# Turn 8 of a two-attention pipeline: projection and splits moved ahead of the exps, three maxima ahead of the last sums

### What does this kernel compute?

```python
x = x + L0(x, f)      # attention, 16 heads of 16: keys x, queries f, a masked length, one self key per query
x = x + L1(x, u)      # attention, 16 heads, per batch either over 32 listed keys or dense with a bias
x = x + x @ W[cat] + b[cat]
h = relu(x @ w1[lang] + b1[lang]) @ w2[lang] + b2[lang]
x = x + layernorm(x + h) * gamma[lang] + beta[lang]

# both attentions
q, k, v = seq @ Wq + bq, seq @ Wk + bk, seq @ Wv + bv
out = softmax(q k^T * scale + bias) @ v
return out @ Wo + bo
```

### What does the change do?

The tables of turn 8 get new steps: `l0_out` alone at step 0, exps from step 1, the splits at steps 4, 5, 5 and 8. ScalarE's load of the lo keys becomes a function of its own, called at the last of the two later split steps. On TensorE the first three maxima of batch 7 are scored in phase X, just ahead of the last sum of batch 6, and left out in phase Y. The order of the fills and maxima of phase Y, turn 8, changes by a few steps.

```diff
-         "X8": {"l1_k": 1, "l0_out": 0, "l1_q": 2},
-         "Y8": {"l1_unfold1": 8, "l1_attnT": 10, "l1_out": 12, "l3_x": 21, "l1_unfold0": 7, "l1_v": 19,
-                "l3_adapt": 23, "l1_maxT": 22, "l3_hidden": 17, "l2_out": 14},
+         "X8": {"l0_out": 0, "l1_q": 1, "l1_k": 2},
+         "Y8": {"l1_unfold1": 8, "l1_attnT": 10, "l1_out": 12, "l3_x": 21, "l1_unfold0": 6, "l1_v": 19,
+                "l3_adapt": 23, "l1_maxT": 22, "l2_out": 15, "l3_hidden": 17},
...
-         "X8": {"l0_out": 2, "l1_q": 2, "l1_k": 1},
-         "Y8": {"l1_unfold0": 8, "l1_unfold1": 8, "l1_out": 12, "l1_attnT": 16, "l2_out": 14, "l3_hidden": 18,
-                "l3_x": 24, "l1_v": 22, "l3_adapt": 23, "l1_maxT": 25},
+         "X8": {"l0_out": 2, "l1_q": 1, "l1_k": 2},
+         "Y8": {"l1_unfold0": 7, "l1_unfold1": 8, "l1_out": 12, "l1_attnT": 15, "l2_out": 15, "l3_hidden": 19,
+                "l3_x": 25, "l1_v": 21, "l3_adapt": 23, "l1_maxT": 24},
...
-             "Y8": (1, 1, 4, 5, 5, 6, 7, 9, 10, 12, 13, 14, 14, 15, 15, 15)}
+             "Y8": (1, 1, 4, 5, 5, 6, 6, 9, 10, 12, 13, 15, 15, 16, 16, 16)}
...
-             "X8": (0, 1, 2, 3, 3, 3, 5, 5, 6, 6, 6, 8, 8, 9, 9, 11),
+             "X8": (1, 1, 2, 2, 3, 5, 5, 5, 5, 6, 6, 8, 8, 9, 9, 10),
...
-SUM_STEPS = {... "X8": (8, 10, 13, 14),
+SUM_STEPS = {... "X8": (7, 10, 12, 14),
-COPY_STEPS = {... "X8": (13, 18), ...}
+COPY_STEPS = {... "X8": (15, 17), ...}
-SPLITS = {... "X8": (5, 9, 13, 21)}
+SPLITS = {... "X8": (4, 5, 5, 8)}
-           ... "self_wv1": 24, ... "dense_w8": 9, ...
+           ... "self_wv1": 21, ... "dense_w8": 7, ...
+AHEAD = 3
...
+            def stack_ready(t, max_layer, per):
+                wait(pe, stack_loaded[max_layer], t.count(lambda i: 16 * per * (i - max_layer + 1)))
+
+            def last_maxima_begin(t):
+
+                stack_ready(t, 1, 2 * NTERM)
+                pe.wait_ge(row_cleared, 16)
+                for e in range(AHEAD):
+                    score_rows(t, "Y", 1, e)
...
-                        if k < len(to_max):
+                        if k < len(to_max) and not (max_layer and t.fixed and t.i == B and to_max[k] < AHEAD):
                             score_rows(t, ph, max_layer, to_max[k])
...
+                        if t.fixed and t.i == B and ph == "X" and g == NGROUP - 1:
+                            last_maxima_begin(t)
                         sum_values(t, ph, exp_layer, g)
...
                     wait(act, part_mid[layer], t.count(lambda i: i - back + 1))
                     load_terms(act, layer, 1, t.i - back, 1)
+
+            def load_lo(t, layer, back):
+
+                if keys_by_scalar(layer, batch_of(t, back)):
                     wait(act, part_lo[layer], t.count(lambda i: i - back + 1))
                     load_terms(act, layer, 2, t.i - back, 1)
...
                         if s == t.at(SPLITS, ph)[2]:
                             split_mid(t, layer, back)
+                        if s == max(t.at(SPLITS, ph)[2:]):
+                            load_lo(t, layer, back)
```

More of the change, by code:

```diff
@@ L108 @@
              "Y0": (0, 1, 2, 2, 3, 3, 4, 4, 5, 6, 8, 8, 8, 8, 9, 9),
[1 row of a table removed]
[1 row of a table added]
              "X9": (0, 0, 0, 0, 0, 0, 0, 0, 0, 0, 1, 1, 1, 2, 3, 3)}
-SUM_STEPS = {"X": (8, 10, 14, 18), "Y": (3, 5, 9, 11), "Y0": (3, 5, 8, 9), "X8": (8, 10, 13, 14),
+SUM_STEPS = {"X": (8, 10, 14, 18), "Y": (3, 5, 9, 11), "Y0": (3, 5, 8, 9), "X8": (7, 10, 12, 14),
              "X9": (4, 4, 15, 25)}
-COPY_STEPS = {"X": (18, 22), "Y": (5, 16), "Y0": (4, 21), "X8": (13, 18), "X9": (7, 19)}
+COPY_STEPS = {"X": (18, 22), "Y": (5, 16), "Y0": (4, 21), "X8": (15, 17), "X9": (7, 19)}
 SPLIT_MAX = {"X": 12, "Y": 21, "X1": 13, "Y8": 23}
-SPLITS = {"X": (6, 7, 11, 13), "Y": (6, 8, 10, 16), "Y0": (8, 11, 14, 19), "X1": (8, 9, 12, 15), "X8": (5, 9, 13, 21)}
+SPLITS = {"X": (6, 7, 11, 13), "Y": (6, 8, 10, 16), "Y0": (8, 11, 14, 19), "X1": (8, 9, 12, 15), "X8": (4, 5, 5, 8)}
 STEP_OF = {"dense_w": 9, "key_w": 9, "x_bo": 7, "max_bias": 15, "self_wv": 24, "self_w": 23, "norm": 0,
-           "norm_end": 0, "layer_norm": 22, "ln_end": 25, "self_w1": 14, "x_bo1": 7, "self_wv1": 24, "max_bias1": 21,
-           "max_bias8": 23, "dense_w8": 9, "key_w8": 8, "layer_norm8": 24, "layer_norm9": 24}
+           "norm_end": 0, "layer_norm": 22, "ln_end": 25, "self_w1": 14, "x_bo1": 7, "self_wv1": 21, "max_bias1": 21,
+           "max_bias8": 23, "dense_w8": 7, "key_w8": 8, "layer_norm8": 24, "layer_norm9": 24}
 WEIGH_LAG = 3
+AHEAD = 3
 DVE_HEADS = (0, 1, 2, 3, 7, 11)
@@ L789, in phase @@
                         per = (2 * NTERM + 1) if not max_layer else 2 * NTERM
-                        wait(pe, stack_loaded[max_layer], t.count(lambda i: 16 * per * (i - max_layer + 1)))
+                        if not (max_layer and t.fixed and t.i == B):
+                            stack_ready(t, max_layer, per)
                         if t.fixed and t.i == 1 and ph == "X":
@@ L794, in phase @@
                             pe.wait_ge(rows_loaded[max_layer], 16 * (3 if max_layer else 2))
-                        if max_layer and t.fixed and t.i == B:
-                            pe.wait_ge(row_cleared, 16)
                     for k in range(max(len(to_max), len(to_exp))):
-                        if k < len(to_max):
+                        if k < len(to_max) and not (max_layer and t.fixed and t.i == B and to_max[k] < AHEAD):
                             score_rows(t, ph, max_layer, to_max[k])
```

### Where does the old version spend its time?

How to read it: one execution, slowest core, us unless ns; L and a number is a source line. 1 busy time by engine, 2 the same in 40 slices (tenths; PEclk the granted TensorE clock), 3 DMA queues, 4 the chain that set the end, 5 groups by cost and what they waited for, 6 DMA issues and landing times. The chain is left out here.

```text
span 569.9 us, 10977 instructions
## 1 busy us (share of the span) xinstructions
PE 489.3 (86%) x3413; PEld 323.0 (57%) x3413; DVE 403.8 (71%) x1173; ACT 269.0 (47%) x490; POOL 172.6 (30%) x161
## 2 busy tenths in 40 slices
PE   8699877879898989988998899898999897858884
PEld 5545455556566656665666566655666455525442
DVE  3393776777677886869596858777778886479663
ACT  1204514817581658345753656275826471540530
POOL 2001201206423552327141823165235602000102
PEclk9959988989999999999999999999999999998998
DMA  6410314140514042413341143204330420051020
GB/s 195 113 40 3 89 60 113 28 125 0 147 38 137 1 113 75 113 39 85 99 112 39 35 120 98 83 0 112 92 94 1 114 75 2 2 141 45 4 70 23
DMA packets 48986, 40.97 MB, mean 72 GB/s; under 512 B 9487, under 2 KB 48952, under 8 KB 48952
## 3 DMA queue, kind: packets, MB, share of 16 engines
q1 hardware_dynamic: 47272, 39.36, 25.2%
q10 hardware_dynamic: 1680, 1.18, 0.7%
HBM read 12.72 MB, written 2.10 MB: 26 GB/s over the span
## 5 line engine op out<-in xcount | busy, mean ns | idle before, releaser
L924 ACT ACTIVATE weights<-ps_exp 128x512 f32<-128x512 f32 x256 | 144.1, 598 | 71.9 <-PE ps_exp L666 68.9
L1085 DVE CUSTOM_DVE_ANT_0 ps_max<-ps_max,max_bias 128x256 f32<-128x256 f32 x256 | 100.5, 458 | 33.2 <-PE ps_max L653 32.8
L1343 POOL TENSOR_TENSOR weights<-weights,key_w 128x512 f32<-128x512 f32 x60 | 85.6, 1450 | 83.6 <-ACT weights L924 83.6
L653 PE MATMUL ps_max<-k_stack,q_stack 97*128 97x256 bf16 x512 | 94.9, 287 | 14.9 <-DMA k_stack<-parts 6.8
L666 PE MATMUL ps_exp<-q_stack,k_stack 100*128 100x256 bf16 x512 | 93.5, 273 | 10.5 <-DMA q_stack<-maxT 5.4
L1078 DVE TENSOR_REDUCE rowmax<-ps_max 128x2 f32<-128x512 f32 x128 | 81.5, 683 | 19.8 <-PE ps_max L653 19.7
L653 PEld LDWEIGHTS ps_max<-k_stack,q_stack 97*128 97x128 bf16 x512 | 45.3, 100 | 51.5 <-DVE rowmax L1078 12.4
L686 PE MATMUL ps_sum<-weights,vals 128*32 128x256 f32 x1024 | 67.9, 385 | 5.8 <-DVE weights L1116 2.5
L666 PEld LDWEIGHTS ps_exp<-q_stack,k_stack 100*128 100x128 bf16 x512 | 47.9, 98 | 39.3 <-ACT weights L924 10.2
L664 PE MATMUL ps_exp<-unlistedT,gate_exp 128*128 128x512 bf16 x128 | 49.2, 384 | 16.2 <-ACT weights L924 9.7
L1116 DVE TENSOR_TENSOR weights<-weights,key_w 128x512 f32<-128x512 f32 x68 | 51.0, 783 | 5.7 <-ACT weights L924 5.6
(11 more groups left out here) (143 smaller groups left out, 709.0 us busy)
## 6 DMA issues: line engine op xcount, KB each, us to landing
q_stack<-parts SPq DMA_DIRECT2D x96, 128.0 KB, 2.4
k_stack<-parts SPq DMA_DIRECT2D x90, 128.0 KB, 2.4
f_in<-in_fside_BxSxS SPq DMA_DIRECT2D x8, 256.0 KB, 2.9
x_in<-in_x SPq DMA_DIRECT2D x8, 256.0 KB, 3.1
wc<-in_L_cond_W SPq DMA_DIRECT2D x8, 256.0 KB, 2.7
out<-x SPq DMA_DIRECT2D x8, 256.0 KB, 2.2
w<-in_w_all SPq DMA_DIRECT2D x2, 512.0 KB, 4.1
w<-in_w_all SPq DMA_DIRECT2D x1, 1024.0 KB, 7.8
```

The lines of the kernel that those rows point to most:

```text
L653: last = mm(dst[:, k * S:(k + 1) * S], q_rows[0:ROWS_MAX, at, k * P:(k + 1) * P], k_rows[0:ROWS_MAX, at, :], start=True, stop=True)
L924: op(weights[:, e % RING, :], ps_exp[:, e % 2, :], ACT.Exp).then_inc(exp_done, 1)
L1085: last = v.tensor_tensor_reduce(scores, scores, max_bias[:, k, :], 1.0, MAX_START, ALU.add, ALU.max, rowmax[1][:, k, slot(e):slot(e) + 1])
L1343: g.tensor_tensor(wt, wt, key_w[:], ALU.mult).then_inc(weighted_pool, 1)
```

### How long did it take before?

| what | value |
|---|---|
| time, median of 3 runs | 575.41 us (570.22 to 576.48) |
| profiled execution, own time | 571.98 us |
| profiled execution, span | 569.9 us |
| TensorE matmul busy | 489.3 us (86%) |
| VectorE busy | 403.8 us (71%) |
| ScalarE busy | 269.0 us (47%) |
| GpSimd busy | 172.6 us (30%) |
| mean granted TensorE clock | 0.966 |

### Did it help?

The kernel now needs 1.3% less time.

| | before | changed |
|---|---|---|
| median of 4 runs | 573.63 us (570.22 to 576.48) | 563.99 us (563.66 to 565.47) |
| profiled span | 569.9 us | 561.8 us |
| TensorE / VectorE busy | 489.3 / 403.8 us | 485.2 / 403.6 us |

The ratio is 0.9865, with a 95% interval of 0.9825 to 0.9904: 7.7 us faster, between 5.5 and 10.0 (573.63 times the ratio's distance from 1). The ratio is taken over the fast runs alone, so it is not that of the two medians (0.9832).

The account below looks back on a forecast made before the run. It took a chain across engines to set turn 8's end, with VectorE deciding once TensorE's wait closes. First maximum 4.8 us earlier plus perhaps 0.6 us gives 575.4 less 5.4, 570.0 us, range 565.5 to 574.5.

Parts of the forecast that it names:

- 5.4 us: Whole kernel: 4.8 us from VectorE's earlier first maximum in turn 8, with perhaps 0.6 us more from TensorE.
- TensorE's 4.59 us wait: Turn 8, after the last sums: TensorE stands for the last batch's key terms; the change was to close this.
- the layer norm's 3.2 us: VectorE, turn 8: 3.2 us of norm ahead of the maxima, no longer hidden, leading to 507.2 against 512.01.
- The term that was mis-sized: VectorE, turn 8: the last weighing was to end about 1.3 us sooner, at 503.5.
- 2.4 us of gap and some clock: TensorE, start of turn 8: what the moved projection was to gain, 2.4 us of idle gap plus unsized clock.
- give much of it back: ScalarE, turn 8: 3.25 us of load issues, now between exps, were to take back much of the projection's gain.
- The 0.6 us from TensorE's clock and the new order of the fills: TensorE: perhaps 0.6 us more gain, on top of the 4.8 us earlier first maximum.
- The way to a slower kernel: ScalarE stalls before the last exps, delaying last sums over 3.25 us: about 578 us; slower by over 1% 0.08.

Follow-up runs that it names:

- second comparison: The changed kernel, run again with no edit, against the kernel before: ratio 0.9882 (0.9824 to 0.994).

### Why the prediction had the direction and the mechanism, and where its sizes were off

Counts in this part start at the transposition of the maxima that ends turn 7, just ahead of all that was changed. The main cause of the gain: the output projection was moved into an idle gap at the start of turn 8, ahead of the exps. Moved alone it brought VectorE's first maximum of that turn 4.03 us sooner and the kernel to 0.9932 of its time (0.9892 to 0.9973). Two parts make that up, the clock and the idle time. With the order of before, but the gap filled by matmuls whose results nobody reads, the projection took 1.89 us instead of 3.46 and the maximum came 1.63 us sooner. The other 2.40 us (30.59 less 28.19) are the new order with the clock up in both: the gap's idle time falls by 1.54 us (2.42 to 0.88), a wait of TensorE for `x1T` of 0.44 us goes, and one for ScalarE's sums shrinks by 0.46 us (1.27 to 0.81), which is 2.44 us. The early splits and loads added 2.69 us (28.19 less 25.50 us to that maximum), and only on top of the moved projection. Together that is 6.72 us to the first maximum at full clock. The forecast was 5.4 us for the kernel. The whole change measured 7.7 us (5.5 to 10.0), and 6.8 us (3.4 to 10.1) in a second comparison (572.34 us times 0.0118).

At the end of turn 8 the two traces of the changed kernel stand closer to the forecast than the times do: 5.30 and 5.17 us sooner than before (49.97 less 44.67 and 44.80). That is partly luck. The clock was low for a while in both, once ahead of the first maximum and once behind it, at about 1.5 us each time, and this hides that one term of the sum was too small and that another did not come.

- **What bounds the stretch.** The prediction named TensorE's 4.59 us wait for the last batch's key terms, and saw that the change would close it. It closed. But closing it is worth little by itself: with the splits moved alone the wait was gone too, and the kernel measured 1.0024 of its time (0.998 to 1.0068). VectorE's work of before had lain inside the wait, and ScalarE's splits and load issues among the exps made the last weighing (VectorE's last product of an exp and its key weights) end 5.61 us later, more than the 3.77 us saved behind it. Of the 5.61 us, 0.77 stood already ahead of the first early split; the other 4.84 are still more than was saved. With the projection first, the same move delays the last weighing by 1.58 us only (20.47 to 22.05 us in the count) and saves 4.27 us behind it (7.72 to 3.45).
- **What decides after.** That VectorE would decide, with the layer norm's 3.2 us ahead of the maxima and no longer hidden, held. VectorE ran without a gap from the last weighings into the maxima, and a norm cut to 32 of 256 columns moved the first maximum by 1.23 us. Of these 1.23 us, 1.00 is the norm's. From the first maximum to the end of the turn it is 17.73 to 17.76 us in six traces of eight, whatever stood ahead; in the other two (19.30 and 19.98 us) the clock fell behind the first maximum and layer 1's projection took 3.52 and 3.75 us instead of 1.97.
- **The term that was mis-sized.** The last weighing was to end 1.3 us sooner, as "2.4 us of gap and some clock" less the load issues that "give much of it back". It ended 1.51 us sooner in the first trace (23.49 against 25.00 us), where the clock was low for a while, and 2.95 us sooner in the second (22.05). By parts, the new order alone brought it 4.53 us sooner (25.00 to 20.47), 1.74 us of that the "some clock" (25.00 to 23.26 with the gap held busy), and the splits and issues took back 1.58 us. The 3.25 us of issues, from which the forecast drew the loss, hold one issue of 1.94 us; among the exps all three issues took 2.04 us. Why that one was long was not tried.
- **The 0.6 us from TensorE's clock and the new order of the fills** did not come: 17.73 us from the first maximum to the end of the turn, against 17.75 before. At the tail 0.34 us were lost (37.85 against 37.51 us from the end of turn 8 to the end of VectorE's last row), about as much as a wait of TensorE for the last layer's constants grew (1.49 against 1.14 us).
- **The way to a slower kernel**, ScalarE stalling at the third key term ahead of the last exps, came at another place. When the splits were moved alone, the second part and its two load issues held ScalarE up, and TensorE stood 2.92 us for an exp; the third term's load took 0.55 us. In the whole change TensorE stands 1.61 us at that place.
- **The absolute time.** The 570.0 us started from 575.4, a median of three. The first comparison had 563.99 us, below the range's 565.5, and the second 567.39; before had 572.3 to 573.6 us in the three comparisons. The outcome held likeliest, a change within 1%, had a chance of 0.56; faster by over 1%, which came, had 0.36. The first two traces differ by 8.1 us, of which 3.18 us lie ahead of turn 8, where the instructions are the same.

The three early maxima did nothing that can be seen: without them the first maximum came at 25.49 us instead of 25.50, since VectorE was still at its norm. How much of the 4.84 us that the splits cost alone is the clock's was not tried.

### What carries over to other kernels?

The longest wait in a trace is not the gain that its removal brings: look at what other engines do inside it, and count what is left once it is gone (here 3.2 us of VectorE's norm). First put ready work into a gap that nothing else can fill; here that paid twice, with idle time (2.40 us) and with TensorE's clock (1.63 us). And compare two traces from a common mark just ahead of the change, since whatever drifts before it is no part of the result.

### What did the runs show of the hardware?

A gap can cost TensorE more than its length. After the 2.42 us gap the granted clock was 0.50, and the projection took 3.46 us instead of 1.89; ten unread matmuls in the gap kept it at 1.00. The Trainium skill, "TensorE: Matmul & The Clock Gate", section "What's actually happening", puts it as "the default state is throttled, and activity releases the throttle"; the held gap agrees, 1.89 against 3.46 us. The length of a wait did not decide it alone: a little ahead of layer 1's projection in phase Y, a wait of 1.66 us was followed by 3.52 us for that projection in one trace of the changed kernel, and one of 1.65 us by 1.97 us in the kernel with the thin norm.

Where the low stretch falls changes from run to run of one program: in the changed kernel it hit the projection of phase X in one trace (3.02 against 1.97 us) and that of phase Y in the other (3.52 against 1.97 us). One trace alone can so misplace about 1.5 us.
